# Key and value projections as quadrant products, with token halves in the output partitions

**Trace summary.** One profiled execution on the slowest core, in us unless ns is written; L12 is line 12 of the kernel. 1 busy time (PEld: TensorE's weight loads), 2 busy tenths in 40 slices (PEclk: granted clock), 3 DMA queues, 4 the chain that ended last, 5 costly groups with the idle time before them and its releaser, 6 DMA issues.

```text
span 275.3 us, 2686 instructions; the slowest of 8 cores (267.9 to 275.3 us)
## 1 busy us (share of the span) xinstructions
PE 205.9 (75%) x810; PEld 72.9 (26%) x810; DVE 200.1 (73%) x222; ACT 145.5 (53%) x224; POOL 156.1 (57%) x99
## 2 busy tenths in 40 slices
PE   0799989898366978388847585496446899999991
PEld 0534353134112522115201141022101233333430
DVE  0444597798396799999988979999999438445542
ACT  1374763156853496964973479536720266433430
POOL 0007515503340368977399755995635919778881
PEclk9999997999957899687965999689855899999998
DMA  6999300000059635898029981799202633455500
GB/s 116 298 302 308 125 0 0 1 0 4 0 145 229 179 83 158 202 233 184 0 79 193 230 205 39 161 211 249 48 0 78 242 130 97 153 185 186 179 5 20
DMA packets 12146, 36.18 MB, mean 131 GB/s; under 512 B 1348, under 2 KB 3684, under 8 KB 11876
## 3 DMA queue, kind: packets, MB, share of 16 engines
q1 hardware_dynamic: 12132, 36.01, 49.3%
HBM read 33.06 MB, written 1.38 MB: 125 GB/s over the span
## 4 chain that ended last, share of the span: by engine, by line
PE 29%; DVE 20%; DMA 13%; issue 8%; ACT 8%; POOL 5%; POOLq 1%; SPq 0%; DVEq 0%; ACTq 0%
DMA arena<-dt_rows 11%; PE psum L935 11%; DVE arena L1319 6%; PE psum L943 5%; PE psum L639 4%; DVE psum L1311 3%; ACT arena L1140 2%; PE psum L832 2%; DVE arena L471 2%; POOL arena L1256 2%; DMA dt_rows<-arena 2%; DVE arena L479 2%; PE psum L890 1%; POOL arena L1037 1%; PE psum L585 1%
## 5 line engine op out<-in xcount | busy, mean ns | idle before, releaser
L1256 POOL TENSOR_TENSOR arena<-arena 128x1024 f32<-128x1024 f32 (+1 forms) x36 | 75.6, 2114 | 36.7 <-DVE arena L1319 35.0
L1319 DVE TENSOR_TENSOR_SCAN arena<-arena,psum 128x1024 f32<-128x1024 f32 (+1 forms) x36 | 73.3, 2045 | 3.6 <-DVE psum L1311 1.2
L1140 ACT ACTIVATE arena<-arena,neg_a 128x510 f32<-128x510 f32 x64 | 41.8, 709 | 22.9 <-DMA arena<-dt_rows 21.6
L1270 POOL TENSOR_TENSOR arena<-arena 128x512 f32<-128x512 f32 x32 | 40.1, 1270 | 12.8 <-ACT arena L1169 12.8
L1311 DVE TENSOR_TENSOR psum<-psum,arena 128x1024 f32<-128x1024 f32 x32 | 38.8, 1211 | 3.2 <-PE psum L857 2.5
L1408 DVE TENSOR_TENSOR arena<-psum,arena 128x512 f32<-128x512 f32 x32 | 21.9, 690 | 22.1 <-POOL arena L1270 21.8
L1169 ACT ACTIVATE arena<-psum 128x512 f32<-128x512 f32 x32 | 19.0, 597 | 30.9 <-PE psum L935 30.8
L935 PE MATMUL psum<-arena,w_raw 64*128 64x512 f32 x128 | 35.0, 649 | 0.0
L890 PE MATMUL psum<-arena,pack 128*32 128x512 f32 x128 | 25.6, 751 | 9.1 <-POOL arena L1256 9.1
L861 PE MATMUL psum<-arena,rsel 96*128 96x512 bf16 x48 | 16.5, 429 | 17.6 <-DVE arena L1319 17.6
L857 PE MATMUL psum<-arena,psel 128*128 128x512 bf16 x48 | 16.7, 506 | 8.9 <-POOL arena L1052 3.7
(11 more groups left out here) (166 smaller groups left out, 284.5 us busy)
## 6 DMA issues: line engine op xcount, KB each, us to landing
arena<-dt_rows SPq DMA_DIRECT2D x32, 512.0 KB, 7.3
arena<-d_rows SPq DMA_DIRECT2D x14, 512.0 KB, 4.5
arena<-in_xin SPq DMA_DIRECT2D x8, 512.0 KB, 12.2
arena<-arena SPq DMA_DIRECT2D x12, 128.0 KB, 6.5
pack<-in_params SPq DMA_DIRECT2D x1, 1178.0 KB, 17.9
w_raw<-in_wmoe SPq DMA_DIRECT2D x1, 1024.0 KB, 19.2
dt_rows<-arena SPq DMA_DIRECT2D x4, 256.0 KB, 2.1
arena<-d_rows SPq DMA_DIRECT2D x4, 256.0 KB, 3.5
```

The source lines that it names most:

```text
L1140: act.activation(by_seq(wide(t.decay, n, 1))[:, :, 1:T], by_seq(wide(t.landing, n, 1))[:, :, 1:T], ACT.Exp, scale=core.neg_a[:, at:at + 1] ...
L1256: pool.tensor_tensor(part, part, t.cm[r % 2].unsqueeze(1).to_broadcast([128, w, WIDE]), ALU.mult).then_inc(S("ch"), w)
L1270: pool.tensor_tensor(part, part, wide(t.landing, n, 1), ALU.mult).then_inc(S("act_d"), 1)
L1319: dve.tensor_tensor_scan(wide(t.state, n, w), wide(t.decay, n, w), wide(t.dx_bank, n, w), 0.0, ALU.mult, ALU.add)\
```

**Starting point.**

| | us |
|---|---|
| device time, median of 3 | 275.69 (275.53 to 275.95) |
| profiled execution, span | 275.3 (cores 267.9 to 275.3) |
| TensorE busy (matmul) | 205.9 |
| VectorE busy | 200.1 |
| ScalarE busy | 145.5 |
| GpSimd busy | 156.1 |

**Task.**

```python
x = features.reshape(b, c, h, s, w, s)                      # c = 64, s = 4, 256 tokens per image
reduce_feats = x.mean((3, 5)).reshape(b, c, hw).transpose(0, 2, 1)
unf = x.transpose(0, 1, 2, 4, 3, 5).reshape(b, c, hw, n).transpose(0, 2, 3, 1)   # n = 16
q = _ln(reduce_feats, ln_q_w, ln_q_b) @ Wq.T
kv = _ln(unf, ln_kv_w, ln_kv_b) @ Wkv.T
attn = softmax(einsum('bhpd,bhpnd->bhpn', q * scale, k), axis=-1)
aggre = einsum('bhpn,bhpnd->bhpd', attn, v)
h = reduce_feats + aggre @ proj_w.T + proj_b
...
h = h + attn_ref(_layernorm(h))      # the two scans
h = h + ffn_ref(_layernorm(h))       # the experts
```

**Change tried.**

- `project_tiles` replaces `project` for keys and values: a chunk is four products of a 64x64 weight block with 64 partitions of pixels, one on each quadrant of the array, instead of two products of the 128x128 weight. The output partitions hold (token half, channel) and the columns hold (image, pixel, token). The evictions and the query product write the result back to the old column order through 4-d views (`chunk_by_batch`).
- Query, its statistics and the output projection are turned between the two layouts by `turn_halves`, four products in place of one; the variance of the pixels goes through a new product with the 0/1 matrix `flip` (`flip_variance`), and its logarithm reads that from PSUM.
- Two of the eight value chunks are copied out of PSUM by VectorE (`copy_v`) instead of ScalarE.
- The first parameter load is cut in two; the second half comes behind the pixels of step 0.
- The orders of attention's calls on GpSimd, ScalarE, VectorE and TensorE, and the order of the slots, are new.

```diff
-PARTS = [("mean", 128), ("sum_c", 32), ("sum_d", 32), ("center", 128), ("ysel", 128), ("dup", 1),
-         ("wq", 128), ("wk", 128), ("wv", 128), ("proj", 128),
-         ("lnq_w", 1), ("lnq_b", 1), ("lnkv_w", 1), ("lnkv_b", 1), ("proj_b", 1)]
+PARTS = [("center", 128), ("wq", 128), ("wk", 128), ("wv", 128), ("lnq_w", 1), ("lnq_b", 1), ("lnkv_w", 1), ("lnkv_b", 1),
+         ("mean", 128), ("sum_c", 32), ("sum_d", 32), ("flip", 128), ("dup", 1), ("proj", 128), ("proj_b", 1)]
...
-    slot_uses = (uses("v", 0, 0, 1) + uses("k", 0, 0, 1, 2, 3) + uses("v", 0, 2) + uses("k", 1, 0) + uses("v", 0, 3)
-                 + uses("k", 1, 1, 2, 3) + uses("p", 0, 0, 1, 2, 3) + uses("v", 1, 0, 1, 2, 3) + uses("p", 1, 0, 1, 2, 3))
+    slot_uses = (uses("v", 0, 0, 1, 2, 3) + uses("k", 0, 0, 1, 2, 3) + uses("v", 1, 0) + uses("k", 1, 0, 1, 2, 3)
+                 + uses("v", 1, 1) + uses("p", 0, 0, 1, 2, 3) + uses("v", 1, 2, 3) + uses("p", 1, 0, 1, 2, 3))
...
+    def by_batch(view):
+        return view.rearrange("p (b n t) -> p b n t", b=HALVES, n=CH // T)
+    def chunk_by_batch(view, c):
+        return by_n(view)[:, c * CH // T:(c + 1) * CH // T, :].rearrange("p n (b t) -> p b n t", b=HALVES)
...
-            sp.dma_start(core.pack[:, 0:EARLY], params[:, 0:EARLY]).then_inc(S("params_in"), 16)
+            sp.dma_start(core.pack[:, 0:FOLDED], params[:, 0:FOLDED]).then_inc(S("params_in"), 16)
             load_pixels(0)
+            sp.dma_start(core.pack[:, FOLDED:EARLY], params[:, FOLDED:EARLY]).then_inc(S("sums_in"), 16)
             load_pixels(1)
...
             def pre_x_rstd(s, par):
-                act.wait_ge(S("x_var"), s + 1)
-                act.activation(rstd[par], rstd[par], ACT.Ln, bias=EPS).then_inc(S("x_ln"), 1)
+                act.wait_ge(S("x_flipped"), s + 1)
+                act.activation(rstd[par], rows, ACT.Ln, bias=EPS).then_inc(S("x_ln"), 1)
...
             # ScalarE's order
             pre_x(0, 0)
             pre_x(0, 1)
             v_out(0, 0)
+            v_out(0, 1)
             pre_x(0, 2)
-            v_out(0, 1)
             pre_x(0, 3)
             pre_rf(0)
             pre_x_square(0)
             pre_q_square(0)
             pre_q_rstd(0)
             bias_q(0)
+            base(0)
             pre_x(1, 0)
+            pre_x(1, 1)
             pre_x_rstd(0, 0)
-            base(0)
-            v_out(0, 2)
-            pre_x(1, 1)
+            pre_x(1, 2)
             pre_rf(1)
-            pre_x(1, 2)
+            v_out(1, 0)
             pre_q_square(1)
             pre_q_rstd(1)
             bias_q(1)
+            pre_x(1, 3)
             exp(0)
-            v_out(0, 3)
+            pre_x_square(1)
             act.wait_ge(S("late_params_in"), 64)
             act.activation(core.neg_a[:, 0:SP], p("f_alog"), ACT.Exp)
             act.activation(core.neg_a[:, SP:2 * SP], p("b_alog"), ACT.Exp).then_inc(S("a_exp"), 1)
-            pre_x(1, 3)
-            prob_high(0)
-            pre_x_square(1)
-            v_out(1, 0)
             pre_x_rstd(1, 1)
             v_out(1, 1)
+            prob_high(0)
             tower_first(0)
...
             # VectorE's order
             mean_last()
+            copy_v(0, 2)
             pre_q_var(0)
+            copy_v(0, 3)
             pre_q(0)
+            pre_x(0, 0)
             weigh_k(0, 0)
             weigh_k(0, 1)
-            pre_x(0, 0)
             weigh_k(0, 2)
             weigh_k(0, 3)
             fold_out_bias()
...
             weigh_k(1, 2)
+            pre_x(1, 1)
+            weigh_k(1, 3)
             split_prob(0)
-            weigh_k(1, 3)
             weigh_v(0, 0)
             weigh_v(0, 1)
             weigh_v(0, 2)
-            pre_x(1, 1)
             weigh_v(0, 3)
...
+            def project_tiles(weights, s, c, dst):
+                for batch, part in ((0, 0), (1, 1), (0, 1), (1, 0)):
+                    own = slice(64 * batch, 64 * batch + 64)
+                    pixels = by_n(xt[s])[own, c * CH // T:(c + 1) * CH // T, part * (T // 2):(part + 1) * (T // 2)]
+                    mm = pe.matmul(dst[64 * part:64 * part + 64, batch * BANK:(batch + 1) * BANK], weights[own, own], pixels,
+                                   start=True, stop=True)
+                return mm
+            def flip_variance(s):
+                pe.wait_ge(S("x_var"), s + 1)
+                project(p("flip"), rstd[s], rows).then_inc(S("x_flipped"), 1)
...
             def sum_scores(s):
                 pe.wait_ge(S("kq"), KCH * (s + 1))
-                pe.wait_ge(S("x_var"), s + 1)
+                pe.wait_ge(S("x_ln"), s + 1)
                 quarters(p("sum_d"), kq).then_inc(S("scores"), 1)
...
             # TensorE's order
             project_v(0, 0)
             project_v(0, 1)
             pre_sum(0, 0)
+            project_v(0, 2)
+            pre_q(0)
+            project_v(0, 3)
+            pre_sum_squares(0)
             project_k(0, 0)
-            pre_q(0)
+            fold_out_bias()
             project_k(0, 1)
-            pre_sum_squares(0)
-            fold_out_bias()
+            flip_variance(0)
             project_k(0, 2)
             project_k(0, 3)
-            project_v(0, 2)
+            project_v(1, 0)
             sum_scores(0)
+            pre_q(1)
             project_k(1, 0)
-            pre_q(1)
-            project_v(0, 3)
+            pre_sum(1, 1)
+            project_k(1, 1)
             fold_late()
-            project_k(1, 1)
             project_k(1, 2)
+            pre_sum_squares(1)
             project_k(1, 3)
-            pre_sum(1, 1)
+            project_v(1, 1)
+            flip_variance(1)
             for c in range(KCH):
                 spread_prob(0, c)
-            pre_sum_squares(1)
-            project_v(1, 0)
             sum_scores(1)
-            project_v(1, 1)
             finish(0)
```

More of the change, by code:

```diff
@@ L90 @@
               (_d + "_skip", 128), (_d + "_bo", 1)]
-PARTS += [("norm_w", 1), ("norm_b", 1), ("conv_w", 3), ("conv_b", 1), ("gate", 32), ("gate_b", 16), ("rank", 16)]
+PARTS += [("ysel", 128), ("norm_w", 1), ("norm_b", 1), ("conv_w", 3), ("conv_b", 1), ("gate", 32), ("gate_b", 16), ("rank", 16)]
 AT, _n = {}, 0
@@ L96 @@
 PACKED = _n
-EARLY = AT["f_win"][0]
+FOLDED, EARLY = AT["mean"][0], AT["f_win"][0]
 class Core:
@@ L194, in uses, with freed @@
         return [(kind, s, c) for c in chunks]
-    slot_uses = (uses("v", 0, 0, 1) + uses("k", 0, 0, 1, 2, 3) + uses("v", 0, 2) + uses("k", 1, 0) + uses("v", 0, 3)
-                 + uses("k", 1, 1, 2, 3) + uses("p", 0, 0, 1, 2, 3) + uses("v", 1, 0, 1, 2, 3) + uses("p", 1, 0, 1, 2, 3))
-    slot_freed = {"v": "v_out", "k": "kq", "p": "av"}
+    slot_uses = (uses("v", 0, 0, 1, 2, 3) + uses("k", 0, 0, 1, 2, 3) + uses("v", 1, 0) + uses("k", 1, 0, 1, 2, 3)
+                 + uses("v", 1, 1) + uses("p", 0, 0, 1, 2, 3) + uses("v", 1, 2, 3) + uses("p", 1, 0, 1, 2, 3))
+    v_by_vector = [(0, 2), (0, 3)]
+    v_by_scalar = [(0, 0), (0, 1), (1, 0), (1, 1), (1, 2), (1, 3)]
+    def freed(kind, s, c):
+        if kind == "v" and (s, c) in v_by_vector:
+            return S("v_copied"), v_by_vector.index((s, c)) + 1
+        if kind == "v":
+            return S("v_out"), v_by_scalar.index((s, c)) + 1
+        return S("kq" if kind == "k" else "av"), KCH * s + c + 1
     def slot_of(kind, s, c):
@@ L205, in slot_before @@
         at = slot_uses.index((kind, s, c)) - 2
-        return None if at < 0 else (S(slot_freed[slot_uses[at][0]]), KCH * slot_uses[at][1] + slot_uses[at][2] + 1)
+        return None if at < 0 else freed(*slot_uses[at])
+    def by_batch(view):
+        return view.rearrange("p (b n t) -> p b n t", b=HALVES, n=CH // T)
+    def chunk_by_batch(view, c):
+        return by_n(view)[:, c * CH // T:(c + 1) * CH // T, :].rearrange("p n (b t) -> p b n t", b=HALVES)
     def chunk(c):
@@ L230, in _, with mean_second @@
         def _(pool):
[L231 to L244, removed]
+            def mean_second():
+                pool.wait_ge(S("rf_sum"), 1)
+                pool.wait_ge(S("x_in1_0"), 16)
+                for c in range(1, KCH):
+                    pool.wait_ge(S(f"x_in1_{c}"), 16)
+                    if c > 1:
+                        pool.wait_ge(S("mean_part"), c - 1)
+                    pool.tensor_tensor(mean_t[:, 0:CH], xt[1][:, chunk(0)] if c == 1 else mean_t[:, 0:CH],
+                                       xt[1][:, chunk(c)], ALU.add).then_inc(S("mean_part"), 1)
+                pool.wait_ge(S("mean_part"), KCH - 1)
+                pool.tensor_tensor(mean_t[:, 0:2 * T], mean_t[:, 0:2 * T], mean_t[:, 2 * T:4 * T], ALU.add)\
+                    .then_inc(S("mean_part"), 1)
+                pool.wait_ge(S("mean_part"), KCH)
+                pool.wait_ge(S("q_mm"), 1)
+                pool.wait_ge(S("h_base"), 1)
                 pool.tensor_tensor(rf, mean_t[:, 0:T], mean_t[:, T:2 * T], ALU.add).then_inc(S("rf_sum"), 1)
@@ L258, in halve_early @@
```

(43 more changed lines are left out.)

**Effect.** New time over old: 1.0541, so slower.

The change made the kernel slower: 289.71 us (median of 4, 288.63 to 292.88) against 275.61 us beside it, a ratio of 1.0541 (95% interval 1.0501 to 1.0581). In a second measurement the changed kernel took 287.42 us against 275.02 us, a ratio of 1.0414 (1.0293 to 1.0536). The ratios compare only executions in the fast state (in a slow one the cores of a die run at a lower granted clock) and are not the quotients of the medians given here. The spans of the profiled executions, 275.3 and 286.6 us, differ by 11.3 us and not by the 14.1 us of the medians.

What follows compares the result with a forecast made beforehand. Up to about 62 us the kernel was taken as one serial attention chain, seldom waiting for TensorE's chunks. Terms of +4 + 5.5 - 2.4, about +7 us, shaded to +6.3, gave 282.0 us, range 276.5 to 286.5.

Steps and rivals of the forecast that it cites:

- The direction: Whole kernel: the change makes it slower, chance 0.79, against faster 0.17 and same 0.04.
- the two places: ScalarE's queue: step 0's score sum waiting for the logarithm (3.3 us), and step 0's rounding behind step 1's work (5.5 us).
- Quadrants halve a chunk, mostly off the chain: TensorE: a chunk falls to about 0.95 us, sixteen save some 15 us, most of it off the attention chain.
- The front gets 2 us shorter: Step 0's key weighing ends about 2 us earlier: smaller first parameters, faster first value chunks, two value copies on VectorE.
- The score sum of step 0 loses 3.3 us to the logarithm behind the base: Step 0's scores also wait for the flipped variance's logarithm, behind the base and two squares on ScalarE: 3.3 us lost.
- The slower score sum: TensorE idles while the scores wait, so step 0's score sum may lose 1.5 us more.
- One more square ahead of the exponential, 1 us: ScalarE: the exponential of step 0 stands behind one more square, 1 us lost.
- 4 was forecast: Step 0's chain up to the exponential: gains and losses so far net to about +4 us.
- Step 0's rounding is queued behind step 1's logarithm, exponential and eviction, about 5.5 us more: ScalarE's L324 queues behind step 1 work that waits for the variance after the third key chunk and a flip: 5.5 us.
- 2.4 us come back in the value weighing: VectorE: four 1.2 us value instructions, spanning 50.31 to 57.61 before, can run back to back, saving 2.4 us.
- Later work inherits the shift: After the attention chain: later work is the same in both kernels and inherits the shift.
- Shading the sum down by 0.7 us because queues may overlap better: Whole sum: about +7 us shaded to +6.3, as the queues may overlap better.

**Why the prediction was wrong.**

**The main cause.** ScalarE's new queue put short, ready and urgent work behind work that was not ready: step 0's logarithm behind the start of step 0's result, so that the score sum came 3.2 us later, and step 0's rounding behind step 1's logarithm, so that it waited 9.8 us. Moving two groups of its instructions, and nothing else, took the changed kernel from 287.42 to 277.69 us on one chip, where the kernel before took 275.02. Beside a kernel before of 274.65 us, the old orders with the new quadrant layout took 276.03 us, and the new orders with the old layout took 284.22. So most of the loss lies in the orders. The new layout alone costs 0 to 2%; what it adds to the new orders (a ratio of 1.0355 without it, 1.0541 and 1.0414 with it) is clear in the first measurement only.

**The direction, and the two places, were right; the size was not.** 282.0 us was forecast, with a range up to 286.5, and 289.71 was measured. One term, the wait at step 0's rounding, carries most of the miss, and the earlier front that was counted on did not come.

- *Quadrants halve a chunk, mostly off the chain.* A chunk went from 1.88 to 1.09 us, where 0.95 was forecast, and the sixteen chunks from 34.9 (18.3 + 16.6) to 21.2 us (12.7 + 8.5) of TensorE's time. None of it arrived at the end: with the old orders and the new layout the time was 276.03 us, no gain. The Trainium skill, "TensorEngine Tiling (Array Packing)", section Available Configurations, has four tiles for 64x64; the trace agrees, as eight records of 64x512 end in 1.09 us where four of 128x512 took 1.88. The same page of the Trainium skill, section PSUM Bottleneck, says that tiling does not speed up the emptying of PSUM, and here too VectorE's key product stayed at 1.22 us for a chunk.
- *The front gets 2 us shorter.* This failed. On the median of the eight cores the last key chunk of step 0 was weighed at 30.59 us in one execution and at 29.24 in another, against 29.36 before: 1.2 us later and 0.1 us sooner. The two value copies and the variance had moved ahead of the key weighing on VectorE, and the key chunk behind the flip made it wait 1.71 us in both traces. With the old orders over the new layout the median was 27.69 us, 1.7 us sooner than before; with the new orders over the old layout it was 31.42 us, 2.1 us later. So the gain was to be had, and the new orders spent it. What each of the moved instructions took of it no run separated.
- *The score sum of step 0 loses 3.3 us to the logarithm behind the base* (ScalarE's start of step 0's result, which waits for VectorE's bias fold). Right: it started 0.39 us after the key weighing before, 3.56 us after it in the changed kernel, 3.2 us more. (The printed 0.5 + 3 x 1.05 is 3.65 us, the whole delay behind the bias fold; less the 0.5 us that stood there before it gives 3.2.) The slower score sum, put at 1.5 us, cost 1.7 us: after a stretch in which TensorE was busy 1.09 of 4.50 us it ran at a granted clock of 0.50 (the 1.2 GHz level) and took 3.64 us instead of 1.92. The 1.5 us had been taken from twelve records that spent 7.08 us before the change, behind only 0.15 us of idle time; six of the eight cores ran them in 5.5 us, so its size came out partly by luck. With the logarithm moved ahead, both terms vanished.
- *One more square ahead of the exponential, 1 us.* Right: it stands between the query's bias and the exponential and took 1.05 us. By then the chain was 6.9 us late on the median core in the first profiled execution, 5.5 in the second; 4 was forecast, and the front that gave nothing back is most of the difference.
- *Step 0's rounding is queued behind step 1's logarithm, exponential and eviction, about 5.5 us more.* This is the term that was mis-sized: 9.8 us passed between GpSimd's last probability and the rounding (9.7 to 10.8 over the eight cores), against 0.03 before. VectorE came to the variance 2 us after the probabilities were ready, behind the late folds and a key chunk; the variance took 1.2 us; on TensorE the rest of a value product and the flip (the product that turns the variance to the new layout), at a granted clock of 0.68 from 56.1 to 59.1 us, took 3.7 us; the three ScalarE instructions 2.9 us. That the order as such is to blame, and not the flip alone, the old layout under the new orders shows: 6.15 us of the same wait without any flip, on all eight cores. The Trainium skill, "Perfetto Trace Analysis", section Tensor Engine Instruction (MATMUL, LD_WEIGHTS), calls ScalarE's and VectorE's queues strict FIFO; the trace agrees, as the rounding was ready at 52.20 and ScalarE stood idle until 59.07.
- *2.4 us come back in the value weighing.* Right: the four instructions took 4.7 us in a row where they had spanned 7.3.
- *Later work inherits the shift.* Right: between the slowest cores step 0's result came 12.7 us later, the first scan 12.8, and the end of the profiled execution 11.3; on the median cores the result came 14.3 us later, and the measured times differ by 14.1.
- *Shading the sum down by 0.7 us because queues may overlap better* went the wrong way; nothing in the rows asked for it.

Open: what makes up the 0.9% that both moves leave, and why the second measurement of the changed kernel lies 2.3 us under the first.

**What to carry to other kernels.**

When a change reorders an engine's queue, take each moved instruction and ask for the latest input of everything now in front of it; a ready 1 us instruction behind an unready one costs the whole wait, and the wait is priced by following the blocker back across all engines to its own start, not by adding up the instructions in the queue. Faster products do not help a chain that waits for other engines, and a TensorE that idles more may run its next piece at a lower clock, so such a gap can be paid for twice, as the score sum was here (1.92 to 3.64 us). To separate a layout from its schedule, run both crosses: the new layout in the old order and the old layout in the new one. Before start times of two traces are compared, look where each traced core stands among its eight: here the slowest core of one trace was 2.0 us behind the median in a stage that the change moved by 1.2.

**What the runs showed of the hardware.**

Two additions of 128x1 on VectorE, both inputs in SBUF (L423 before, L441 after), took 0.22 us together on two cores and 1.53 to 1.61 us on all the others of the eight profiled executions. On the two, the traced core of the kernel before and one more of that execution, they started after the end of GpSimd's 128x1024 product (at 45.61, the product ended at 45.59). On all the others, six cores of the kernel before among them, they started while that product ran, and the next VectorE instruction came within 0.02 us of the product's end (52.21 and 52.20 in the trace of the changed kernel). From the timeline of the kernel before and that of the changed kernel:

```profile
45.61 0.22 DVE L423 TENSOR_TENSOR cols<-pack 128x1 f32<-128x1 f32 x2
```

```profile
50.70 1.58 DVE L441 TENSOR_TENSOR cols<-pack 128x1 f32<-128x1 f32 x2
```

VectorE's products with one input in PSUM showed nothing of the kind (1.16 to 1.23 us beside the same GpSimd work). The Trainium skill, "SBUF — State Buffer", section Who interferes with whom, says that a VectorE instruction with two SBUF inputs contends with a GpSimd instruction that reads SBUF, its second input coming through a shared read interface; the trace agrees in every core, though no run changed this alone. Small as they are, these two additions stand in the chain of waits of the changed kernel with 1.50 us. They are no cause of the loss, as most cores of the kernel before have them too.

TensorE's slower spells mostly went with its idle time: the same sixteen records took 1.92 us at a granted clock of 1.00 and 3.64 us at 0.50, and the flip, 1.98 us in step 0, took 2.68 to 3.75 us in step 1 of the kernels with the new orders. The granted clock of a row does not tell it all: the first sum of the pixels in the changed kernel took 3.64 us at 14.71 us, in a stretch that is listed at 1.00, and no run shows why.
